# First batch: two modulations ahead of its norm, the other ten and the weight absorption behind its index scores

### Which function is being tuned?

```python
x = L0_attn_x
mod = (_silu(L0_c) @ L0_wmod).reshape(L0_c.shape[0], 6, 1, -1)
sa, ca, ga, sb, cb, gb = (mod[:, 0], mod[:, 1], mod[:, 2], mod[:, 3], mod[:, 4], mod[:, 5])
ga = (2 * (ga >= 0) - 1) * jnp.maximum(jnp.abs(ga), 0.25)
gb = (2 * (gb >= 0) - 1) * jnp.maximum(jnp.abs(gb), 0.25)
h = _layernorm(x, axis=-1) * (1 + ca) + sa
x = x + ga * _L0_attn_ref(h, ...)      # latent attention; an index network picks 96 keys by top-k
h = _layernorm(x, axis=-1) * (1 + cb) + sb
x = x + gb * _L0_ffn_ref(h, ...)       # itself two layers of windowed attention with a gated feed-forward
...
# second layer: six modulations of its own, plain attention, 8 of 16 experts and a shared one
```

### What does the change do?

In the first round of stream 0, TensorE computes modulations 0 and 1 ahead of the first variance, and the other ten together with the absorption behind the index scores. VectorE's preamble copies out two modulations; the copy of the other ten, the gate operations and the reciprocal move into `absorbed()`, which now runs between the sum of the index scores and the top-k search. ScalarE's copies into `w_vo4` move behind the relu of the index scores. The three tables are new for the whole program; `BUSY` holds 732 fill matmuls in all instead of 263.

```diff
 STEPS_IN_TURN = {
...
-BUSY = [("00e8f00000000000000000000000000000000000000005005000005050000305000000000000000000000000000000000000000000000000"
...
+BUSY = [("40h4ng000000000000400530000020000070004000000000i000000081048749040000000000300000000000000000000010000000000008"
...
+            def modulations(first, end):
+                for j in range(first, end):
                     last = mm(ps[:, 4, B * j:B * j + B], wmod[:, j // 6, D * (j % 6):D * (j % 6) + D], c_act[:, j // 6, :],
                               start=True, stop=True)
                 last.then_inc(sig("mod_mm"), 1)
+
+            def absorb():
+
+                yield
+                pe.wait_ge(sig("mod_first_set"), 1)
+                modulations(2, 12)
                 yield
                 pe.wait_ge(sig("absorb_loaded"), 16 * len(absorb_loads))
...
                 if (r, s) == (0, 0):
-                    yield from absorb()
+                    yield
+                    pe.wait_ge(sig("wmod_loaded"), 16)
+                    pe.wait_ge(sig("c_act_ready"), 1)
+                    modulations(0, 2)
                 yield from ln_var(0)
...
                 last.then_inc(*one("iscore_mm"))
                 yield
+                if (r, s) == (0, 0):
+                    yield from absorb()
+                    yield
                 claim([3], ("q_latent", 1))
...
             def absorbed():
 
                 yield
+                dve.wait_ge(sig("mod_mm"), 2)
+                last_ = st.mark(dve.tensor_copy(modT[:, 2:12, :], ps[:, 4, 2 * B:12 * B].rearrange("p (j b) -> p j b", b=B)))
...
+                last_ = st.mark(dve.tensor_tensor(gate, sign, size, ALU.mult))
+                yield
+                st.wait(last_)
+                st.mark(dve.reciprocal(gate_inv[:, :], modT[:, 11, :]))
                 dve.wait_ge(sig("absorb_mm"), 1)
...
                 yield from modulated(0, m.hT, 1)
-                if (r, s) == (0, 0):
-                    yield from absorbed()
...
                 ins.then_inc(*one("isummed"))
+                if (r, s) == (0, 0):
+                    yield from absorbed()
                 yield
                 for x in range(0, RANKS, 8):
...
             dve.wait_ge(sig("mod_mm"), 1)
-            st.link(dve.tensor_copy(modT[:, :, :], ps[:, 4, 0:12 * B].rearrange("p (j b) -> p j b", b=B)))
...
+            st.link(dve.tensor_copy(modT[:, 0:2, :], ps[:, 4, 0:2 * B].rearrange("p (j b) -> p j b", b=B)))
+            dve.tensor_scalar(modT[:, 1, :], modT[:, 1, :], 1.0, None, ALU.add).then_inc(sig("mod_first_set"), 1)
+            dve.wait_ge(sig("mod_first_set"), 1)
```

More of the change, by code:

```diff
@@ L97 @@
 STEPS_IN_TURN = {
[L98 to L147, removed]
-}
-BUSY = [("00e8f00000000000000000000000000000000000000005005000005050000305000000000000000000000000000000000000000000000000"
[L150 to L154, removed]
@@ L155 @@
-LENT = ("2302465701564762352742672532716724236302015203216430743654372074025623323301561076014302732235465737210627730230"
-        "53272031210372061707566107431506")
+    "pe": ("01110c130111031308120a110812031203140212011506140511011101150412071201110111011102120113031501110116021203150214"
+            "0711031102120211071109110211011103110414071103140111011301180211011b02110112031703130112011301130416041106110312"
+            "09120311041201110211041201110515041402150314011d0214011501150218031101130111021201110212031501130212021201120211"
+            "0113011101110311210112041101211102112311211121022103270211211123112111210221112101210122031121110121011101210611"
+            "011101120a120111022202220121021101210111051123132113061501142111031101210611021121032101210214011121112102122117"
+            "03180214021207140211041401110611021102120111051407130811071401150219011a021101150113031301120212011a041205110911"
+            "0311011107120311021405110711081101110215011402150215041502120118011701130217011301120111011302110112011401130212"
+            "0211011202120212011103110121022211220412220211012311231121112411012301112101211102110213032111021204110111011206"
+            "1103112204230212041123122113041201130215011101110421110121081103241103110112220222022111211101162114021801110314"
+            "01110914021102120713091102130411021102110111011104110412021102180114021m0214011104120112021201140115041204110611"
+            "01110111071102110c1501110112021106110311031201150219031601180114051302130115021701120111021301110111011301130112"
+            "0111021302110213011201110111011103122111022101112311021125021123022101250121112112210112022111022103120821012212"
+            "2104120411021121021101240222031201221121160411021401140313011103142111011103130211031202241201110221011602210221"
+            "0317051103120212061202150711031101110211091102110411041105130111021401110113011a0116021a041501170113011803110312"
+            "0c1109120314091201110311081201110311021501180112021a011501150513011101130116021302120113031202160112011101130311"
+            "0113021202110311211121112211271124122412221121132o"),
@@ new lines @@
+    "act": ("110j120111021306110112011201110115011104120215021302110413011106120111031208130814021104150212011503110314011304"
+            "1201110313041102110411021101120212011101150112031502170212011103120316021105110213011104110311031201120211021201"
+            "1103110412011502160217011101170211021301120212011305120112021601160111021109130413012104110112022101130221112212"
+            "01110c1122012306112111221202110121012102221201211321011302120113011501110213021102112202110212210314220121031102"
+            "120e210122130511011101110112211302140211041301130111011103110111011301110111011503120111021103140415021202130111"
+            "0117021302130418011101120611021103110111081203130214041102110111021202120215011501110111021104140112021502130111"
+            "0215011a01120112031102120h2103221121110411051101120722152112220211230221130211012103152115031a021201130212210112"
+            "0111220413211121042101110214041102110c23011222052111021101122116021404110212011103110213011301110211021203130412"
+            "0211021101130211011201150118011201150113031302120112021101110311031102120412051101110112041405110211011301110115"
+            "03130112011602110111021203140113021202120211021g0211011203110b12011305122111011102110122120511211123061103110321"
+            "1121022403150221012111011303112211211401140412011201140111011123110211021101122306170811021707221221011405112104"
+            "1103110112021101120412031201110214011304130612041203170111011702120215011301110111011603120111011303120411061301"
+            "110512011102110414021202120212021601140111011304140211021302130212041g0212041105110a13211221122513231723142f"),
@@ new lines @@
+    "dve": ("0b110z0k12031101140112021101130514041402110111011702170118011206110214011301120213011104120111061406130111011102"
+            "1101120415011501110111021401110113021105180311041104120b11061101160313011301110112021401120216011301140411011401"
+            "1207140111011302110612061207130312051101110215011501180315011701150111011502140311011103120411011203130512041201"
+            "1h0322042701250121011107210521022204210d110221120a24012112210121012102210122112401220123012103210111021206180213"
+            "02190411011g2213021221110211210621061221152111210117011205120121032101150422042101132105211221011101170111011201"
+            "170111011402110313031103130811061504110117011202110212011b011401120111021201140311041301110412061201120711011106"
+            "13021102211101110111011103110112011101140111031601150411021d01110215061101120211011204120413011h0111011404122501"
+            "21012101250b2105210322062102210821012201210823012101110211211102210113041124012101210213230311022114011221160112"
+            "0112011501160214011101162114211121072102120117211121110213041201130611051324112103110123022103211304110111011121"
+            "122112011101160111011402150211011202110711031107120311051402150218021i021203150312021206110112021121011104120811"
+            "01110613021204160111021101110112011101150211021601110116031502120113011101110211041503110311011101120212031k0112"
+            "05270121022502220421072102210k22012101210711221301220112011104210221042304221202260122110511011n0321192119011122"
+            "0221011103211103120121162101130112021302140211051706122311211202142112011321031102221201110711011201120211031101"
+            "1202110b12021203110814011401140211021901140119031201130111021201120111041104150611081201120512031202132101110313"
+            "0211011301120113031a02150214011102150313041101120511031101130213031i01110112042m11221122142v"),
@@ new lines @@
+    "pool": ("011103110b14011901120h15011c01110g14011d03132101120421012105210327011d012411230122011102210d1h07110c1i0413032211"
+            "08220226160117210124110121011121012201210d19011802110f1901190313012209210121032401221c21130121112406210b11211401"
+            "1c211106210b13011f03132k"),
```

(62 more changed lines are left out.)

### Where does the old version spend its time?

The page is one execution under the profiler, slowest core; times in us unless marked ns, Lnnn a source line. Parts: engine busy times, 40 slices in busy tenths (PEclk is TensorE's granted clock), DMA queues, the critical chain, the costliest instruction groups (busy, mean ns, idle before and its releaser), DMA issues.

```text
span 1306.1 us, 29304 instructions
## 1 busy us (share of the span) xinstructions
PE 1152.0 (88%) x11097; PEld 810.2 (62%) x11097; DVE 887.3 (68%) x2802; ACT 869.3 (67%) x2271; POOL 376.1 (29%) x644
## 2 busy tenths in 40 slices
PE   7789888879999988888999988888799998898897
PEld 5556555645867555555767755565577766555576
DVE  2875777573886867765678576766477787777534
ACT  3445887737775778855867586874685777885573
POOL 0440344110640433310532133331053233431013
PEclk9898999989999999999999889999999999999999
DMA  9131000000121100000112000000011300000000
GB/s 320 52 89 24 2 2 1 1 1 5 58 46 46 26 2 1 1 2 5 53 26 71 22 3 1 2 1 1 9 54 24 85 10 2 5 1 1 1 1 9
DMA packets 31932, 34.79 MB, mean 27 GB/s; under 512 B 19184, under 2 KB 23856, under 8 KB 31280
## 3 DMA queue, kind: packets, MB, share of 16 engines
q1 hardware_dynamic: 31792, 32.92, 8.6%
HBM read 25.46 MB, written 7.44 MB: 25 GB/s over the span
## 4 chain that ended last, share of the span: by engine, by line
PE 49%; ACT 23%; DVE 16%; POOL 4%; issue 4%; DMA 3%; SPq 1%; POOLq 0%; DVEq 0%; ACTq 0%
ACT arena L1545 5%; ACT arena L1286 5%; PE ps L824 4%; PE ps L642 3%; PE ps L1248 3%; DVE small L2079 3%; ACT arena L1598 3%; PE ps L1258 2%; PE ps L1239 2%; PE ps L1143 2%; DMA idxb<-idx_scratch 2%; PE ps L705 2%; PE ps L1069 2%; ACT L1275 2%; PE ps L1162 2%
## 5 line engine op out<-in xcount | busy, mean ns | idle before, releaser
L1286 ACT ACTIVATE arena<-ps 128x512 f32<-128x512 f32 (+8 forms) x576 | 256.9, 469 | 151.8 <-PE ps L1162 20.5
L1545 ACT ACTIVATE arena<-arena,small 128x128 f32<-128x128 f32 (+1 forms) x256 | 129.7, 509 | 1.8 <-DVE small L2016 1.5
L2265 POOL TENSOR_TENSOR arena<-arena 128x256 f32<-128x256 f32 x64 | 48.3, 754 | 263.0 <-DVE arena L1751 260.9
L2079 DVE TENSOR_REDUCE small<-ps 128x4 f32<-128x1024 f32 x64 | 75.4, 1219 | 32.8 <-PE ps L1143 32.4
L1731 DVE CUSTOM_DVE_ANT_0 arena<-ps,mask_w_bf 128x128 f32<-128x128 f32 (+1 forms) x256 | 67.5, 320 | 40.4 <-PE ps L766 40.1
L2354 POOL TENSOR_TENSOR late<-late 128x256 f32<-128x256 f32 x32 | 24.2, 755 | 227.0 <-ACT late L1668 227.0
L1598 ACT ACTIVATE arena<-ps 128x512 f32<-128x512 f32 x128 | 66.4, 603 | 33.0 <-PE ps L1182 32.8
L1751 DVE TENSOR_TENSOR arena<-ps,xtab 128x1024 f32<-128x1024 f32 x64 | 77.5, 1216 | 11.1 <-PE ps L824 7.6
L705 PE MATMUL ps<-packed,arena 128*128 128x128 f32 x384 | 62.1, 286 | 18.6 <-DVE arena L1722 6.0
L1248 PEld LDWEIGHTS ps<-w_experts,late 128*128 128x128 f32 x544 | 67.4, 196 | 8.0 <-DVE late L2179 2.8
L1940 DVE TENSOR_TENSOR gath<-ps,rank_tab 96x512 f32<-96x512 f32 x96 | 63.1, 686 | 13.6 <-PE ps L650 7.3
(11 more groups left out here) (297 smaller groups left out, 2922.5 us busy)
## 6 DMA issues: line engine op xcount, KB each, us to landing
idxb<-idx_scratch SPq DMA_DIRECT2D x24, 512.0 KB, 5.1
score_scratch<-arena SPq DMA_DIRECT2D x96, 64.0 KB, 1.7
w_experts<-in_experts SPq DMA_DIRECT2D x3, 1088.0 KB, 16.6
w_wqkv<-in_wqkv SPq DMA_DIRECT2D x1, 1536.0 KB, 9.2
arena<-score_scratch SPq DMA_DIRECT2D x96, 16.0 KB, 2.1
arena<-in_x SPq DMA_DIRECT2D x8, 128.0 KB, 2.2
out_x<-late SPq DMA_DIRECT2D x8, 128.0 KB, 1.9
packed<-in_packed SPq DMA_DIRECT2D x2, 431.0 KB, 3.9
```

What stands on the lines that cost most here:

```text
L1286: return act.activation(dst, src, ACT.Copy)
L1545: ins = act.activation(probs, probs, ACT.Exp, bias=nb[s][:, i, h:h + 1], scale=cqs[s][:, T, hh_:hh_ + 1], accum_out=ls[s][:, i, h:h + 1])
L2079: st.mark(dve.tensor_reduce(to, src, AX.X, ALU.max))
```

### How fast was the old version?

| | |
|---|---|
| time, median of 3 runs | 1307.58 us (1304.67 to 1308.66) |
| the profiled execution | 1307.94 us, span 1306.1 us |
| mean granted TensorE clock | 0.981 of full speed |
| busy: TensorE matmul, weight load | 1152.0 us (88%), 810.2 us |
| busy: VectorE, ScalarE, GpSimd | 887.3 us (68%), 869.3 us (67%), 376.1 us (29%) |
| chain that ended last, by engine | TensorE 49%, ScalarE 23%, VectorE 16%, GpSimd 4%, issue 4%, DMA 3% |

### Did it help?

Run time went down by 1.1%.

The changed kernel takes 1290.99 us (median of 4 runs, 1287.34 to 1293.23); the kernel before took 1306.55 us (median of 4 runs). The ratio is 0.9892, 95% interval 0.9862 to 0.9922: 1.1% faster, 14 us by the ratio and 15.6 us between the medians.

What follows compares the result with a forecast made beforehand. The prediction took one dependent chain, not throughput, to set the time of the first 50 us. From 1307.6 us it took 3 for the front and 2.6 for fills holding the clock: 1302 us, range 1290 to 1313.

Steps and rivals of the forecast that it cites:

- The front's chain comes about 10 us earlier.: First 50 us: first norm, projections and index scores about 10.2 us earlier, as 20 modulation matmuls and the absorption move behind.
- The moved 10.3 us make the first queries 2.4 us late and leave the indices only 4.7 us of lead.: Between index scores and latent queries: moved TensorE work delays the first query product 2.4 us; top-k search ends 4.7 us earlier.
- The front gains 3 us.: First 50 us: of the roughly 10.2 us earlier scores, 3 us survive as gain in the kernel's time.
- More fills hold the clock, worth 2 to 3 us net of their own delay.: Whole program: 732 fill matmuls instead of 263 may hold 2.4 GHz, some 2 to 3 us net; 2.6 in the sum.
- The way to a slower end, overrunning fills and late queries.: Late query chain releases the first gather; fills overrun their waits by a few tenths each: 1314 us; chance of slower 0.20.

### Why the prediction held, and which of its steps did not

The forecast was 1302 us, faster with a chance of 0.50, within 1290 to 1313; measured were 1291.0 us. The direction held, and the range by 1 us. The likeliest value was 11 us too slow, and the reasons given were in part the wrong ones: about half of the forecast gain was put on the front (the first 50 us, where the change moves work), and the sum had no term for the new step order, without which the new fills brought nothing. That the forecast held is in part luck.

**The main cause of the gain is the rewritten tables, step order and fill counts together, not the moved work.** With the front put back as it was, order and fills there included, and the tables behind the second batch's index scores new, the kernel took 1294.7 us against 1305.8 for the kernel before: 11.1 us of the gain are there without any of the move. With the front moved and the old order and old fills behind it, the kernel took 1306.2 us against 1305.6 before: nothing that the runs resolve. With the front moved, all four combinations were run:

| | old fill counts | new fill counts |
|---|---|---|
| old order behind the front | 1306.2 us | 1307.7 us |
| new order | 1301.5 us | 1291.0 us |

Neither part pays by itself as much as the two do together. The new order alone is 4.7 us (its interval overlaps with those of the old order), the new fills in the old order nothing, and in the new order 10.5 us.

- *"The front's chain comes about 10 us earlier."* Held: the first variance matmul starts at 11.66 us instead of 22.28.
- *"The moved 10.3 us make the first queries 2.4 us late and leave the indices only 4.7 us of lead."* Wrong, for the queries in direction too: their product came 3.0 us earlier (29.30 against 32.30 us), and the indices were stored 10.2 us earlier (35.60 against 45.78 us). The forecast had the absorption end near 32.7 us (its own terms, 22.3 and 10.3, give 32.6); it ended at 27.18. The moved 20 modulation matmuls took 2.33 us instead of 20/24 of 4.99, and the absorption 4.1 us (23.07 to 27.18 us) instead of 6.1. At their old place TensorE was slow: in the kernel before, a pair of 128x128 by 128x256 f32 matmuls took 1.20 us there, at 22.28 us, and 0.60 at 35.68 us.
- *"The front gains 3 us."* This step failed. The gather needs queries and indices, waits for the queries, and starts at 53.87 us instead of 55.40: of the indices' 10.2 us, 1.5 are left there, and 5.1 at the second batch's index store. In the time the move brought nothing that the runs resolve, neither in the old order nor in the new one with equal fills in the front (1297.1 us with the move, 1294.7 without, with overlapping intervals). The forecast left out what the move does to the clock. In the moved absorption, about 25.4 us, the granted clock falls to 0.50 (1.2 GHz), and it stays there until 35.6 us, or until 42.5 us with the old fills in the front; before, the clock column shows about 7 us at half, from 41 us on (the column misses the program's start in every kernel, as the last section shows). In both of these pairs, with the old fills in the front, the mean granted clock was lower with the move: 0.979 against 0.985 in the old order, 0.986 against 0.993 in the new one. At about 0.9 us for each thousandth (a straight line through ten runs of the changed kernel with the old fills) that is some 5 to 6 us taken back; this is an estimate, and no run holds the clock fixed.
- *"More fills hold the clock, worth 2 to 3 us net of their own delay."* The mechanism was right, the size was not; this is the term that missed most of the 11 us. In the new order the new counts brought 10.5 us: the mean granted clock was 0.976 to 0.986 in the runs with the old counts and 0.989 to 0.994 with the new ones, and by the 0.9 us for each thousandth some 8.5 of the 10.5 us are the clock's. The forecast treated the fills' delay as a small toll. In the new order it was small: 65.5 us more of fills took 56.3 us of idle time, and the other matmuls became 22.6 us shorter. In the old order the same fills took only 36.2 us of idle time; the other 29.0 us of them used up the 28.9 us by which the other matmuls became shorter.
- *The way to a slower end, overrunning fills and late queries.* A part of it is real: put into the old order, the new fills took 1308.5 us against 1305.6, at a clock of 0.990 to 0.995, while four runs of the kernel before at 0.990 to 0.993 took 1301.4 to 1305.1 us. In the order they were counted for it did not happen. The queries do release the first gather, but they came early and not late.

The clock's rise goes with TensorE's activity in these rows: the granted clock was 0.50 from 30 to 35 us, while the fills kept TensorE busy for 5.00 of the 5 us, and 0.94 from 35 to 40 us. The Trainium skill says so in "TensorE: Matmul & The Clock Gate", section "What's actually happening": TensorE is throttled by default, and activity releases the throttle. The trace agrees for this rise, but not for the fall: between 25 and 26 us the clock fell with TensorE busy all the time since 10 us, since 20.67 us with the moved modulations and the absorption. The Trainium skill's section "HAM oscillation — how this bites in real kernels" on the same page blames idle gaps of TensorE for losses of the clock. The runs agree in part: the new fills in the old order left 36 us less of idle time and had the higher clock (0.990 to 0.995), but the fall in the absorption came nearly 2 us ahead of the wait of 2.13 us for VectorE.

What stays open: how the 11.1 us behind the front divide into order and fills with the old front, which was not run; whether the 3.7 us between that kernel and the changed one are real; how the 10.5 us of the fills divide between the front and the rest; why the clock falls in the absorption; and which single fills overrun in the old order.

### What carries over to other kernels?

When a small move comes with regenerated schedule tables, splice old and new tables at a point behind the move before crediting the move: here it was worth nothing in the time and the tables 11 us. Fill matmuls paid here only in the order they were counted for; compare how much idle time they took, not only how far the clock rose (56 of 65 us of idle time in one order, 36 of 65 in the other, at nearly the same clock). Compare runs at equal clock too, since a move that lengthens a stretch at half clock can give back there what it gained. Feeding one input of a join earlier is worth at most the lead of the other input: the indices came 10.2 us early, the queries 3.0, the gather 1.5.

### What did the runs show that was not expected?

The granted-clock column reads 1.00 from 0 to 25 us, but the first rows there run at half speed. In the kernel before, the same pair of matmuls, 128x128 by 128x256 f32:

```profile
10.14 1.22 PE L616 MATMUL ps<-arena,center_mat 128*128 128x256 f32 x2 [2.47 <-ACT arena L1286]
...
22.28 1.20 PE L623 MATMUL ps<-arena,mean_mat 128*128 128x256 f32 x2
...
35.68 0.60 PE L623 MATMUL ps<-arena,mean_mat 128*128 128x256 f32 x2
```

At the start of these executions the durations tell the clock and that column does not. In the changed kernel, where 17 fills stand behind the variance matmul, the projections are at full speed from 15.72 us on, in the middle of heavy loading (DMA share 1.05 from 15 to 20 us), so loading by itself is not what slows them:

```profile
15.72 0.60 PE L897 MATMUL ps<-arena,packed 128*128 128x256 f32 x2
```

In the kernel before the corresponding row still took 1.06 us at 26.26 us, with 14 fills ahead of it that had started at 23.28 us. With the front put back and the same 14 fills it took 0.60 us at 25.68 us, so the moment varies from one execution to another. Part of what the front gained is a TensorE that is fast 10 us sooner, an effect that no duration of the rows at their old place foretells.
